# First attention of a two-layer gated network: value product turned round, two router jobs made one

## The chip, the core and the metric

The kernel runs on one core of a Trainium2 chip. Engines work side by side and meet through semaphores: TensorE (PE, with its weight loads as PEld), VectorE (DVE), ScalarE (ACT), GpSimd (POOL) and the queue that issues most DMAs (SP). The metric is the device time of one launch in microseconds; lower is better. "Hi" and "lo" below are the two parts of a float32 number, so that a product of two such numbers takes three fast matrix passes.

## What is computed

x has 16 batches of 100 tokens and 256 columns; the context has 361 rows per batch. Two layers follow each other, each a cross-attention and a mixture of experts. The change touches the first attention and what prepares the first experts:

```python
q = (layernorm(x) @ Wq + bq)            # 16 heads of 64
k, v = ctx @ Wk + bk, ctx @ Wv + bv     # 361 rows
attn = softmax(q @ k.T / 8)             # per head, 100 x 361
out = (attn @ v) @ Wo + bo + layernorm(x)
x = x + tanh(g) * layernorm(out) * gamma + beta
# router of the experts: logits over 8 experts, the best two per token;
# a token's slot in its expert's list = expert's first slot + tokens that chose it before
```

## The kernel before

`attention0` (from line 656) walks over 16 batches in 8 pairs; a pair is 32 steps, one per head, written (even, h) and (odd, h) for the pair's two batches. Each engine has a program of its own, in a fixed order, and no planner reorders it. In step h, TensorE does the scores of head h (`scores_of`, L845 and L846), turns the probabilities of head h-2 (`turn`, L854, three transposes), then the step's side jobs, then the value product of head h-3 (`values`, L866): probabilities, transposed, are the weights (100 columns), the values (64 columns) stream through, and eight heads lie side by side in one bank, 100 tokens x 512. VectorE takes the row maximum (L1022) and copies the turned probabilities (L1029); ScalarE does the exponentials (L958).

Side jobs (`side_jobs0`, L297) are the projections for the coming batch and the rest of the last ones: K and V (L971, L983), Q (L979, L1065), OT (transposes of the scaled outputs), OP (output projection), XT (transposes of the normalised rows), logits, ranks and totals of the router. Each writes the next of three banks, in turn (`RING = 3`, L284). So a job on TensorE waits until the job three places ahead of it has been read (L782). ScalarE reads a bank in the same step; VectorE reads it one step later, behind that step's maximum and copy (the loop from L1107). K is read by both: ScalarE writes the hi part, VectorE the lo part (L1056, two instructions).

The order of the jobs around the change: (even, 10) K, ranks, totals; (even, 11) V; (odd, 9) OP, Q; (odd, 10) K, ranks, totals; (odd, 11) V, Q. After heads 7 and 15, `scale_o` (L1032) on VectorE, at the start of steps 11 and 3, takes inverse sums (L1038) and scales the 100x512 bank into rows (L1041); OT jobs at steps 12 and 4 turn them, ScalarE writes the hi part (L987), VectorE the lo part (L1072). `ranks` multiplies by a triangle of ones, `totals` by all ones, and L1092 adds the totals to `t.base`.

The second attention (from line 1158) has the other form of the value product: values are weights of 32 columns at one of four column positions, probabilities stream through (L1434), inverse sums are spread on GpSimd (L1468) and turned in a job RB (L1390), VectorE multiplies (L1617), ScalarE writes the hi part (L1570) and GpSimd the lo part (L1473).

Of the kernel before, what the change touches and what calls it, by code (L numbers as in the profile page):

```python
# [21 lines left out]
P = 128  # L22
# [3 lines left out]
H = 16  # L26
# [8 lines left out]
E = 8  # L35
# [76 lines left out]
def allocate_persistent(nc, ctx, t):  # L112
# [19 lines left out]
    t.base = sb("next_slot", [S, E])  # L132
    t.slots, t.y_slots = sb("token_slots", [S, B, 2]), sb("token_y_slots", [S, B, 2], U32)
# [8 lines left out]
def prepare(nc, t, dram, inputs):  # L142
    with ExitStack() as ctx:
# [79 lines left out]
        def _(dve):  # L223
# [24 lines left out]
            for e in range(E):  # L248
                dve.memset(t.iota[:, e:e + 1], float(e))
                dve.memset(t.base[:, e:e + 1], float(e * CAP))  # L250
# [38 lines left out]
class Job:  # L289
# [3 lines left out]
    def __init__(self, part, kind, batch, args, step):  # L293
        self.part, self.kind, self.batch, self.args, self.step = part, kind, batch, args, step


def side_jobs0(batch, h, odd):  # L297
# [50 lines left out]
PARTS = ("prologue", "first", "middle", "last", "tail")  # L348
PAIR_OF = {"prologue": 0, "first": 0, "last": PAIRS - 1, "tail": PAIRS}


class Plan:
# [3 lines left out]
    def __init__(self, side_jobs, prologue, act_kinds, dve_kinds, ring=RING, tail=1):  # L356
        self.ring, self.tail = ring, tail
        self.kinds = {"act": act_kinds, "dve": dve_kinds}
        self.jobs, count = [], {"all": 0, "act": 0, "dve": 0}
        for part in PARTS:  # L360
            if part == "last":
                for key in count:
                    count[key] += (PAIRS - 3) * self.per[key]
            before = dict(count)
            for where, (kind, batch, args) in self._listed(part, side_jobs, prologue):
                job = Job(part, kind, batch, args, where)
                job.n, job.n_act, job.n_dve = count["all"], count["act"], count["dve"]
                count["all"] += 1
                count["act"] += kind in act_kinds
                count["dve"] += kind in dve_kinds  # L370
                self.jobs.append(job)
            if part == "middle":
                self.per = {key: count[key] - before[key] for key in count}
                assert self.per["all"] % ring == 0

    def _listed(self, part, side_jobs, prologue):
        if part == "prologue":
            return [(None, j) for j in prologue]
        pair = 1 if part == "middle" else PAIR_OF[part]
        return [((local, h), j)  # L380
                for local in range(self.tail if part == "tail" else 2) for h in range(H)
                for j in side_jobs(local, h, local == 1) if 0 <= 2 * pair + j[1] < B]

    def of(self, part, where=None):
        return [j for j in self.jobs if j.part == part and (where is None or j.step == where)]

    def count(self, part, pair, job, who):

        n = {"act": job.n_act, "dve": job.n_dve}[who] + 1
        if part == "middle":  # L390
            return pair * self.per[who] + (n - self.per[who])

        return n + (PAIRS - 3) * self.per[who] if part in ("last", "tail") and job.part == "middle" else n

    def number(self, part, pair, job):

        return pair * self.per["all"] + (job.n + 1 - self.per["all"]) if part == "middle" else job.n + 1

    def before(self, job):

        k = self.jobs.index(job) - self.ring
        return self.jobs[k] if k >= 0 else None

    def latest(self, part, where, kind, *args):

        if isinstance(where, Job):
            known = self.jobs[:self.jobs.index(where)]
# [248 lines left out]
def attention0(nc, t, dram, inputs):  # L656
# [6 lines left out]
    with ExitStack() as ctx:  # L663
# [11 lines left out]
        def sem(name):  # L675
            return passing(n + name)
# [1945 lines left out]
```

## Time and profile before

| | us |
|---|---|
| median of 3 runs | 1775.83 (1771.05 to 1776.0) |
| the profiled execution | 1771.91 |
| its span, first to last instruction | 1770.2 |
| first score matmul of the first attention | 80.29 |
| first score matmul of its last head | 827.10 |

Busy shares of the span: TensorE 84%, weight loads 78%, VectorE 66%, ScalarE 60%, GpSimd 25%. A busy TensorE isn't one at its peak: its matmuls overlap, so the distance from one start to the next is the cost. The granted clock is 1.00 at 2.4 GHz and 0.50 at 1.2 GHz.

### The profile page before, as it was taken

Reading aid. Unit: us, or ns where it says so; the run is one execution under the profiler, and the core shown is the slowest. Engines: PE = TensorE matmul, PEld = TensorE weight load, DVE = VectorE, ACT = ScalarE, POOL = GpSimd, SP = SyncE. Lnnn points to the kernel's source line nnn. Section 1 sums busy time; section 2 is a strip of 40 time slices with the busy share of each in tenths; the row PEclk is TensorE's granted clock in tenths of the full one; section 3 lists DMA queues with packets and bytes.
Section 4 is the critical chain, followed back from the end, with each engine's and each line's share of the span. In section 5 each row is a group of like instructions: output and inputs, shape, how many; then the busy total and the mean of one; then the engine's idle time right before and its main releaser. Section 6 shows DMA issues by size and latency. Waiting matters only on the chain. (4 is left out here: it accounts for less than half of the span.)

```text
span 1770.2 us, 34342 instructions
## 1 busy us (share of the span) xinstructions
PE 1492.1 (84%) x11776; PEld 1384.4 (78%) x11776; DVE 1160.1 (66%) x2825; ACT 1056.8 (60%) x2626; POOL 445.9 (25%) x466
## 2 busy tenths in 40 slices
PE   1899999999999999998289999513999999839998
PEld 0799888888888888888189999502888888729998
DVE  5577777777777777776344444354677777756665
ACT  3677665656666565653088888401788888722222
POOL 4101111111111111111266656483122221230000
PEclk9899999999999999998599999756899999959999
DMA  5210110011111111000186766213888778332100
GB/s 149 88 33 33 38 37 34 10 37 33 37 38 37 38 37 38 6 6 6 48 285 223 244 236 209 76 54 79 163 140 159 139 139 146 60 115 86 52 25 19
DMA packets 100336, 151.87 MB, mean 86 GB/s; under 512 B 25942, under 2 KB 86942, under 8 KB 99878
## 3 DMA queue, kind: packets, MB, share of 16 engines
q1 hardware_dynamic: 96070, 143.11, 30.5%
q0 software_dynamic: 4096, 6.57, 1.4%
q8 instruction: 97, 1.59, 0.4%
q14 instruction: 73, 0.60, 0.1%
HBM read 124.24 MB, written 41.91 MB: 94 GB/s over the span
## 5 line engine op out<-in xcount | busy, mean ns | idle before, releaser
L958 ACT ACTIVATE a_probs<-a_ps_scores,a_minus_max 100x361 f32<-100x361 f32 x256 | 144.1, 563 | 164.6 <-DVE a_minus_max L1022 161.4
L1022 DVE TENSOR_REDUCE a_minus_max<-a_ps_scores 100x1 f32<-100x361 f32 x256 | 135.9, 531 | 144.3 <-PE a_ps_scores L846 141.0
L1584 DVE TENSOR_REDUCE a_minus_max<-a_ps_scores 100x1 f32<-100x361 f32 x256 | 133.1, 529 | 75.6 <-PE a_ps_scores L1410 73.9
L866 PEld LDWEIGHTS a_ps_o<-a_values,a_probsT 121*100 121x100 f32 x1536 | 174.3, 174 | 7.6 <-issue 1.2
L866 PE MATMUL a_ps_o<-a_values,a_probsT 121*100 121x64 f32 x1536 | 178.4, 254 | 1.4 <-issue 1.1
L1056 DVE SCALAR_TENSOR_TENSOR a_keys<-a_ps_ring,bias_cols,a_keys 64x362 fp32r<-64x362 f32 x256 | 152.2, 595 | 20.7 <-ACT a_keys L971 15.3
L1514 ACT ACTIVATE a_probs<-a_ps_scores,a_minus_max 100x361 f32<-100x361 f32 x256 | 146.8, 575 | 22.4 <-DVE a_minus_max L1584 21.5
L103 PE MATMUL a_ps_ring<-a_wv_hi,a_ctxT_hi 128*121 128x512 f32 (+1 forms) x288 | 120.7, 419 | 31.9 <-DVE a_keys L1056 31.4
L971 ACT ACTIVATE a_keys<-a_ps_ring,bias_cols 64x362 fp32r<-64x362 f32 x256 | 141.9, 554 | 5.8 <-PE a_ps_ring L105 1.7
L979 ACT ACTIVATE a_queries_high<-a_ps_ring,bq_scaled 64x200 fp32r<-64x200 f32 (+1 forms) x288 | 116.1, 403 | 33.5 <-PE a_ps_ring L105 29.7
L103 PE MATMUL a_ps_ring<-a_ctxT_hi,a_wk_hi 128*128 128x362 f32 x320 | 119.5, 373 | 8.0 <-DVE a_keys L1056 5.1
L1419 PE MATMUL a_ps_probsT<-identity,a_probs 100*121 100x100 f32 x768 | 120.5, 265 | 3.1 <-DVE a_probsT L1590 3.0
L1419 PEld LDWEIGHTS a_ps_probsT<-identity,a_probs 100*121 100x121 f32 x768 | 115.7, 186 | 7.1 <-issue 5.8
L854 PE MATMUL a_ps_probsT<-identity,a_probs 100*121 100x100 f32 x768 | 118.9, 263 | 0.0
L1029 DVE COPY a_probsT<-a_ps_probsT 121x300 f32<-121x300 f32 x256 | 117.7, 460 | 1.8 <-PE a_ps_probsT L854 1.8
L854 PEld LDWEIGHTS a_ps_probsT<-identity,a_probs 100*121 100x121 f32 x768 | 117.0, 185 | 0.2
L2457 ACT ACTIVATE e_hidden<-e_ps_hidden,bias_cols 128x400 f32<-128x400 f32 x72 | 42.8, 594 | 119.6 <-PE e_ps_hidden L105 105.1
L1410 PE MATMUL a_ps_scores<-a_keys_stacked,a_queries_stacked 128*100 128x362 f32 x256 | 96.6, 378 | 17.2 <-DMA a_keys_stacked<-keys_scratch 11.2
L104 PE MATMUL a_ps_ring<-a_wv_lo,a_ctxT_hi 128*121 128x512 f32 (+1 forms) x288 | 109.0, 379 | 0.0
L105 PE MATMUL a_ps_ring<-a_wv_hi,a_ctxT_lo 128*121 128x512 f32 (+1 forms) x288 | 108.5, 377 | 0.0
L104 PE MATMUL a_ps_ring<-a_ctxT_lo,a_wk_hi 128*128 128x362 f32 x320 | 106.9, 334 | 0.0
L105 PE MATMUL a_ps_ring<-a_ctxT_hi,a_wk_lo 128*128 128x362 f32 x320 | 105.7, 330 | 0.0
(369 smaller groups left out, 4663.7 us busy)
## 6 DMA issues: line engine op xcount, KB each, us to landing
e_w_raw<-in_moe_w_dram SPq DMA_DIRECT2D x80, 512.0 KB, 6.4
a_keys_stacked<-keys_scratch SPq DMA_DIRECT2D x96, 181.0 KB
moe_x_scratch<-in_ctxT_dram SPq DMA_DIRECT2D x16, 1008.0 KB
a_ctx_raw<-in_ctxT_dram SPq DMA_DIRECT2D x33, 361.0 KB, 7.8
e_gate<-gates_scratch SPq DMA_DIRECT2D x4, 1600.0 KB, 7.3
keys_scratch<-a_kT_hi SPq DMA_DIRECT2D x16, 362.0 KB, 8.0
keys_scratch<-a_kT_lo SPq DMA_DIRECT2D x16, 362.0 KB, 8.7
e_x_rows<-moe_x_scratch SPq DMA_DIRECT2D x20, 256.0 KB, 2.8
```

The costliest lines, as they stand in the source:

```text
L103: pe.matmul(out, left[0], right[0], start=first, stop=False)
L104: pe.matmul(out, left[0], right[1], start=False, stop=False)
L105: return pe.matmul(out, left[1], right[0], start=False, stop=last)
L854: ins = pe.transpose(t_ps[h % 2][0:KR, k * S:(k + 1) * S], probs[h % 4][:, k * KR:(k + 1) * KR], t.ident[0:S, 0:S])
L866: ins = pe.matmul(o_ps[0:S, at:at + dv], pT[h % 2][:, k, :], V[:, k, h, :], start=k == 0, stop=k == KT - 1)
L958: act.activation(probs[h % 4][:, 0:SC], s_ps[h % 2][0:S, 0:SC], ACT.Exp, bias=minus_max[:, h % 4:h % 4 + 1], accum_out=row_sum[:, local, h ...
L971: ins = act.activation(keys[rows, 2 * c + side, :], bank[rows, 0:CM], ACT.Identity, bias=biases["K"][rows, c:c + 1])
L1022: dve.tensor_reduce(minus_max[:, h % 4:h % 4 + 1], s_ps[h % 2][0:S, 0:SC], AX.X, ALU.max, negate=True).then_inc(neg_max, 1)
L1056: ins = dve.scalar_tensor_tensor(out=keys[HALF[1 - side], 2 * c + side, :], in0=bank[rows, 0:CM], scalar=biases["K"][rows, c:c + 1], in1=k ...
L1419: ins = pe.transpose(t_ps[h % 2][0:KR, k * S:(k + 1) * S], probs[h % 4][:, k * KR:(k + 1) * KR], t.ident[0:S, 0:S])
L1514: act.activation(probs[h % 4][:, 0:SC], s_ps[score_bank(local, h)][0:S, 0:SC], ACT.Exp, bias=minus_max[:, h % 4:h % 4 + 1], accum_out=row_ ...
L1584: dve.tensor_reduce(minus_max[:, h % 4:h % 4 + 1], s_ps[score_bank(local, h)][0:S, 0:SC], AX.X, ALU.max, negate=True).then_inc(neg_max, 1)
```

## The change

The first attention takes over the second one's form, with two column halves: a pair of heads shares one 128-row bank, the even head in rows 0 to 63 and the odd one in rows 64 to 127. Value products run only in even steps, for two heads at once, 12 instructions of 64-column weights with 100 columns streaming. The turned probabilities get four buffers. The output comes out transposed (128x400 for eight heads). OT goes; RB turns the spread inverse sums at steps 2 and 10; ScalarE copies them to `o_flat`, VectorE multiplies (steps 3 and 11), ScalarE writes hi at steps 4 and 12, GpSimd lo. Totals go; `ranks` adds a second matmul over `seen`, a running sum on VectorE. Logits move from step 2 to 1, ranks from 10 to 8, choosing experts from 5 to 4, placing from 11 to 9, sharing out from 12 to 10, the scatter from 12 to 10. The job list is now written out for all pairs, which gives waits on the same counts. Buffers for the router's transposes and for `y_slots` move, and one small instruction goes from the map of the experts.

```diff
@@ side_jobs0
-    if h == 4:
-        jobs.append(("OT", prev, (1,)))
-    if h == 12:
-        jobs.append(("OT", batch, (0,)))
+    if h == 1:
+        jobs.append(("logits", older, ()))
+    if h == 2:
+        jobs.append(("RB", prev, (1,)))
+    if h == 10:
+        jobs.append(("RB", batch, (0,)))
     if h >= 2 and h % 2 == 0:
         jobs.append(("K", nxt, (h // 2 - 1,)))
...
-    if h == 2:
-        jobs.append(("logits", older, ()))
-    if h == 10:
+    if h == 8:
         jobs.append(("ranks", older, ()))
-        jobs.append(("totals", older, ()))
@@ attention0
-        pT = [sb(f"probsT{k}", [KR, KT, S]) for k in range(2)]
+        pT = [sb(f"probsT{k}", [KR, KT, S]) for k in range(4)]
-        SPLIT_AT, LANG_AT, CHOOSE_AT, RANKS_AT, SCATTER_AT = 14, 3, 5, 10, 12
+        SPLIT_AT, LANG_AT, CHOOSE_AT, RANKS_AT, SCATTER_AT, HIGH_AT = 14, 2, 4, 8, 10, 4
@@ tensor
+                elif j.kind == "RB":
+                    pe.wait_ge(wide_ready, 2 * b + j.args[0] + 1)
+                    for c in range(hpo // 2):
+                        ins = pe.transpose(bank[:, c * S:(c + 1) * S],
+                                           inv_wide[:, 2 * c:2 * c + 2, :].rearrange("s h v -> s (h v)"),
+                                           t.ident[0:S, 0:S])
                 elif j.kind == "OP":
+                    pe.wait_ge(o_low, 2 * (b + 1))
...
                 elif j.kind == "ranks":
                     pe.wait_ge(routing.hits, b + 1)
-                    ins = pe.matmul(bank[0:S, 0:E], routing.earlier[:], routing.both[:], start=True, stop=True)
-                elif j.kind == "totals":
-                    ins = pe.matmul(bank[0:S, 0:E], routing.all_ones[:], routing.both[:], start=True, stop=True)
+                    pe.matmul(bank[0:S, 0:E], routing.earlier[:], routing.both[:], start=True, stop=False)
+                    ins = pe.matmul(bank[0:S, 0:E], routing.all_ones[:], routing.seen[:], start=False, stop=True)
...
             def values(name, pair, local, h):
                 pe.wait_ge(copied, G(pair, local, h) + 1)
-                if h % hpo == 0:
+                if h % hpo == 1:
...
-                at = (h % hpo) * dv
+                at = (h % hpo) // 2 * S
                 for k in range(KT):
-                    ins = pe.matmul(o_ps[0:S, at:at + dv], pT[h % 2][:, k, :], V[:, k, h, :],
-                                    start=k == 0, stop=k == KT - 1)
+                    for side, rows in enumerate(HALF):
+                        g = h - 1 + side
+                        ins = pe.matmul(o_ps[rows, at:at + S], V[:, k, g, :], pT[g % 4][:, k, :],
+                                        start=k == 0, stop=k == KT - 1)
                 ins.then_inc(av, 1)
@@ gpsimd
+                    if h in (0, hpo) and (b := half_of(name, pair, local, h)) is not None:
+                        pool.wait_ge(inv_ready, b + 1)
+                        pool.tensor_copy(inv_wide[:], row_inv[:, :, None].to_broadcast([S, hpo, dv]))\
+                            .then_inc(wide_ready, 1)
+                    if h in (HIGH_AT, HIGH_AT + hpo) and (b := half_of(name, pair, local, h)) is not None:
+                        pool.wait_ge(o_high, b + 1)
+                        pool.tensor_tensor(oT_half(1, b), o_flat[:], oT_half(0, b).bitcast(F32), ALU.subtract)\
+                            .then_inc(o_low, 1)
@@ scalar
+                elif j.kind == "RB":
+                    wait(act, o_low, 2 * b + j.args[0])
+                    ins = act.copy(o_flat[:], bank[:, 0:hpo // 2 * S])
...
+                        act.wait_ge(o_scaled, b + 1)
+                        act.copy(oT_half(0, b), o_flat[:]).then_inc(o_high, 1)
@@ vector
+            def invert_sums(b):
+                dve.wait_ge(exped, hpo * (b + 1))
+                dve.reciprocal(row_inv[:], row_sum[:, b // 2 % 2, b % 2 * hpo:(b % 2 + 1) * hpo]).then_inc(inv_ready, 1)
+            def scale_o(name, pair, local, h, b):
+                dve.wait_ge(av, hpo // 2 * (b + 1))
+                rb = plan.latest(name, pair, (local, h), "RB")
+                dve.wait_ge(job_act, plan.count(rb, "act"))
+                dve.tensor_tensor(o_flat[:], o_ps[:, 0:hpo // 2 * S], o_flat[:], ALU.mult).then_inc(o_scaled, 1)
...
                 elif j.kind == "ranks":
-                    ins = dve.tensor_tensor(routing.rank[:], bank[0:S, 0:E], t.base[:], ALU.add)
-                elif j.kind == "totals":
-                    dve.tensor_tensor(t.base[:], t.base[:], bank[0:S, 0:E], ALU.add).then_inc(job_dve, 1)
-                    dve.wait_ge(job_dve, plan.count(name, pair, j, "dve"))
+                    dve.tensor_tensor(routing.rank[:], bank[0:S, 0:E], t.first_slot[:], ALU.add).then_inc(job_dve, 1)
+                    dve.wait_ge(job_dve, plan.count(j, "dve"))
+                    dve.tensor_tensor(routing.seen[:], routing.seen[:], routing.both[:], ALU.add)
                     return
```

## Rows read from the trace of the kernel before

**Rows 1.** The page, part 2: granted TensorE clock in 40 slices of the span.
```profile
PEclk9899999999999999998599999756899999959999
```

**Rows 2.** Windows: stretch, length, busy PE, PEld, DVE, ACT, POOL, clock, DMA share, GB/s.
```profile
454.50:553.47 98.97, 91.94 (x666) 85.17 (x664) 72.96 (x190) 62.93 (x159) 16.67 (x23) 0.95 0.10 34
454.50:501.10 46.60, 43.70 (x319) 40.59 (x318) 34.87 (x92) 27.29 (x71) 7.06 (x12) 0.96 0.11 36
...
159.20:204.30 45.10, 42.19 (x319) 39.41 (x318) 34.90 (x92) 27.34 (x71) 7.29 (x12) 1.00 0.11 37
484.32:491.09 6.77, 4.35 (x21) 3.53 (x19) 4.04 (x13) 1.50 (x4) 2.83 (x5) 0.75 0.01 2
493.61:496.18 2.57, 2.57 (x20) 2.26 (x19) 1.94 (x4) 1.77 (x5) 0.21 (x1) 1.00 0.19 52
533.64:541.76 8.12, 5.71 (x26) 4.92 (x25) 4.04 (x13) 1.89 (x5) 3.98 (x6) 0.60 0.00 0
544.47:547.74 3.27, 3.27 (x27) 2.86 (x25) 3.02 (x9) 2.35 (x6) 0.00 (x0) 1.00 0.01 3
```

**Rows 3.** Waits of TensorE, 80 to 830 us: total, times, longest.
```profile
PE a_ps_ring L103 <- DVE a_keys L1056: 39.4, 26, 2.4
```

**Rows 4.** Timeline of TensorE: start, us, what, and idle time before it.
```profile
487.59 0.78 PE L103 MATMUL a_ps_ring<-a_wv_hi,a_ctxT_hi 128*121 128x512 f32 x1 [2.42 <-DVE a_keys L1056]
...
510.41 0.36 PE L103 MATMUL a_ps_ring<-xnormT_hi,a_wq_hi 128*128 128x200 f32 x1 [1.00 <-DVE a_keys L1056]
```

**Rows 5.** Timeline of VectorE in step (even, 11), which began at 484.32.
```profile
484.79 0.69 DVE L1041 TENSOR_TENSOR a_o_rows<-a_ps_o,a_row_inv 100x512 f32<-100x512 f32 x1
485.40 0.52 DVE L1022 TENSOR_REDUCE a_minus_max<-a_ps_scores 100x1 f32<-100x361 f32 x1
...
486.33 1.20 DVE L1056 SCALAR_TENSOR_TENSOR a_keys<-a_ps_ring,bias_cols,a_keys 64x362 fp32r<-64x362 f32 x2
```

**Rows 6.** Timeline of TensorE, steps (even, 0) to (even, 2).
```profile
455.13 0.41 PE L103 MATMUL a_ps_ring<-a_ctxT_hi,a_wk_hi 128*128 128x362 f32 x1
...
456.21 0.66 PE L866 MATMUL a_ps_o<-a_values,a_probsT 121*100 121x64 f32 x6
456.68 0.39 PE L845 MATMUL a_ps_scores<-a_keys,a_queries_high 128*100 128x362 f32 x1
...
457.31 0.29 PE L103 MATMUL a_ps_ring<-xnormT_hi,a_wq_hi 128*128 128x100 f32 x1
...
458.00 0.70 PE L866 MATMUL a_ps_o<-a_values,a_probsT 121*100 121x64 f32 x6
...
460.35 0.25 PE L103 MATMUL a_ps_ring<-router_w_hi,q_xT_hi 128*100 128x12 f32 x1
...
460.90 0.72 PE L866 MATMUL a_ps_o<-a_values,a_probsT 121*100 121x64 f32 x6
```

**Rows 7.** Timeline of TensorE in the second attention, around a value block.
```profile
1312.02 0.46 PE L1419 MATMUL a_ps_probsT<-identity,a_probs 100*121 100x100 f32 x3
1312.41 0.72 PE L1434 MATMUL a_ps_o<-a_probsT,a_values 121*32 121x100 f32 x24
1313.06 0.41 PE L1410 MATMUL a_ps_scores<-a_keys_stacked,a_queries_stacked 128*100 128x362 f32 x1
```

**Rows 8.** Groups by line and shape, 1300 to 1500 us: count, busy, mean ns, idle before.
```profile
L1434 PE MATMUL a_ps_o<-a_probsT,a_values 121*32 121x100 f32 x984 | 29.6, 253 | 1.0 <-ACT a_probsT L1521 0.7
```

**Rows 9.** Timeline of VectorE at the start of a pair, which began at 454.50.
```profile
455.66 0.86 DVE L1065 SCALAR_TENSOR_TENSOR a_queries_low<-a_ps_ring,bq_scaled,a_queries_high 64x200 fp32r<-64x200 f32 x2 [1.91 <-ACT a_queries_high L979]
456.55 0.37 DVE L1081 TENSOR_TENSOR q_xT_lo<-a_ps_ring,q_xT_hi 128x200 fp32r<-128x200 f32 x1
```

**Rows 10.** Groups by line and shape in the second attention, 1300 to 1500 us.
```profile
L1473 POOL TENSOR_TENSOR a_oT_lo<-a_o_flat,a_oT_hi 128x400 fp32r<-128x400 f32 x10 | 10.5, 1048 | 79.2 <-ACT a_oT_hi L1570 79.2
L1468 POOL COPY a_inverse_wide<-a_row_inv 100x512 f32<-100x512 f32 x11 | 6.7, 610 | 0.0
L1617 DVE TENSOR_TENSOR a_o_flat<-a_o_and_sums,a_ps_ring 128x400 f32<-128x400 f32 x10 | 5.6, 560 | 0.0
```

More of the change, by code:

```diff
@@ L289, with __init__ @@
 class Job:
-    def __init__(self, part, kind, batch, args, step):
-        self.part, self.kind, self.batch, self.args, self.step = part, kind, batch, args, step
+    def __init__(self, pair, kind, batch, args, step):
+        self.pair, self.kind, self.batch, self.args, self.step = pair, kind, batch, args, step
 def side_jobs0(batch, h, odd):
@@ L376, in _listed @@
-    def _listed(self, part, side_jobs, prologue):
-        if part == "prologue":
+        self.jobs, n_act, n_dve = [], 0, 0
+        for pair in range(-1, PAIRS + 1):
+            for where, (kind, batch, args) in self._listed(pair, side_jobs, prologue):
+                job = Job(pair, kind, batch, args, where)
+                job.n, job.n_act, job.n_dve = len(self.jobs), n_act, n_dve
+                n_act += kind in act_kinds
+                n_dve += kind in dve_kinds
+                self.jobs.append(job)
@@ L387, in count, with of @@
[L387 to L397, printed above, removed]
+    def of(self, name, pair, where=None):
+        pair = -1 if name == "prologue" else pair
+        return [j for j in self.jobs if j.pair == pair and (where is None or j.step == where)]
@@ L399, in before, with count, number, latest @@
+    def count(self, job, who):
+        return {"act": job.n_act, "dve": job.n_dve}[who] + 1
+    def number(self, job):
+        return job.n + 1
     def before(self, job):
-        k = self.jobs.index(job) - self.ring
-        return self.jobs[k] if k >= 0 else None
-    def latest(self, part, where, kind, *args):
+        return self.jobs[job.n - self.ring] if job.n >= self.ring else None
+    def latest(self, name, pair, where, kind, *args):
         if isinstance(where, Job):
-            known = self.jobs[:self.jobs.index(where)]
+            known = self.jobs[:where.n]
@@ L408, in latest @@
         else:
-            known = [j for j in self.jobs if PARTS.index(j.part) < PARTS.index(part)
-                     or j.part == part and (j.step is None or j.step < where)]
+            pair = -1 if name == "prologue" else pair
+            known = [j for j in self.jobs if j.pair < pair or j.pair == pair and (j.step is None or j.step < where)]
         return [j for j in known if j.kind == kind and j.args[:len(args)] == args][-1]
@@ L1115, in part @@
                         copy_turned(pair, *back)
-                    for j in plan.of(name, steps(name)[n_step - 1]) if n_step else ():
+                    if h in (0, hpo) and (b := half_of(name, pair, local, h)) is not None:
+                        invert_sums(b)
+                    for j in plan.of(name, pair, steps(name)[n_step - 1]) if n_step else ():
                         read(name, pair, j)
@@ L1281, in store_keys @@
                 b, k = 2 * pair + batch, batch % 2
-                last = [j for j in plan.of(name) if j.kind == "K" and j.batch == batch][-1]
-                wait_apart(sp, (job_dve, plan.count(name, pair, last, "dve")),
+                last = [j for j in plan.of(name, pair) if j.kind == "K" and j.batch == batch][-1]
+                wait_apart(sp, (job_dve, plan.count(last, "dve")),
                            (kx_in[k], KX_LOADS * (pair + batch // 2)))
@@ L1867, in make @@
         step, against, along, one = self.step, self.against, self.along, slice(0, 1)
-        step(dve, 1, dve.scalar_tensor_tensor(out=self.rows[:], in0=t.iota[:], scalar=-float(CAP), in1=t.base[:],
-                                              op0=ALU.mult, op1=ALU.add))
         dve.wait_ge(self.made, CAP // TILE + NT)
-        step(dve, 2, dve.tensor_tensor(self.over[:], against(self.rows, CAP // TILE), along(self.steps, E),
+        step(dve, 1, dve.tensor_tensor(self.over[:], against(t.counts, CAP // TILE), along(self.steps, E),
```

218 lines of the change are left out of this document (95 added, 123 removed).

## Prediction

> **What bounds the kernel now.** I read the clock line of the page first, then the windows, the waits of TensorE, and the timelines of TensorE and VectorE in the steps that the windows single out. The first attention runs from 80.29 to 827.10 us, nearly half the time, with a clock line of mostly 9 [rows 1]. A pair of batches takes 98.97 us; TensorE is busy 91.94 of it, VectorE 72.96, ScalarE 62.93, GpSimd 16.67 [rows 2]. So TensorE sets the pace, and what counts is its start-to-start distance and its stops.
>
> The stops have one place. Step (even, 11) takes 6.77 us at a mean clock of 0.75, while (even, 13), with the same kind of job, takes 2.57 at 1.00; (odd, 11) takes 8.12 at 0.60 against 3.27 at 1.00 for (odd, 13) [rows 2]. In (even, 11) TensorE waits 2.42 us for the lo part of K, and its next matmul, at the lower level of 1.2 GHz, lasts 0.78 [rows 4]. The wait comes from the ring: ranks and totals follow K(10), so V(11) needs the bank of K(10), three jobs before, and VectorE reads that bank only in step 11, behind the scaling, the maximum and the copy: it ends 3.21 us into the step [rows 5]. 39.4 us of waits are of this sort, 26 times [rows 3]. The clock falls in these steps: batch 2, with the same jobs as the later even ones, stays at 1.00 and takes 45.10 us, while batch 8 takes 46.60 at 0.96 [rows 2], so a fall costs 1.5 there. Not every stop does it: behind the 1.00 us stop of step (odd, 3) the next matmul lasts 0.36, not twice that [rows 4].
>
> **The change, part by part** (1.00 clock unless said).
>
> *Removed: the stop at step 11.* In the new order (even, 8) has K, ranks; (even, 9) OP; (even, 10) RB, K; (even, 11) V. V(11) then needs the bank of OP(9), read in step 10; in the odd batch V(11) needs Q(9), Q(11) needs RB(10), which ScalarE reads. No job at step 11 needs a bank that VectorE still holds. Gain: 6.77 - 2.57 = 4.20 for the even batches 4 to 14 (6), 4.20 - 1.5 = 2.7 for batch 2, and 8.12 - 3.27 = 4.85 for the odd batches 3 to 13 (6; batch 15 projects nothing ahead): 25.2 + 2.7 + 29.1 = 57.0 us.
>
> *Removed: smaller stops.* The 1.00 us at (odd, 3) [rows 4] goes, since Q(3) then needs RB(2). The rest of the stops in a pair, at totals, ranks, OT(4) and K(8), I put at 1.2 us: 39.4 less 13 x 2.42 and 6 x 1.00 leaves 1.9 us for other waits on K in six pairs [rows 3, 4], 0.3 a pair, and the router jobs of step (odd, 10) have two more of the half-microsecond kind, an estimate. 6 pairs x 2.2 = 13 us.
>
> *Value products.* Before: six instructions in 456.68 - 456.21 = 0.47 us per head [rows 6], 0.94 for two. After: twelve for two heads, 64-column weights, 100 columns streaming. The nearest rows are the second attention's: 24 instructions, same 100 columns and rows, with 32-column weights in four positions, take 1313.06 - 1312.41 = 0.65 us, while each lasts 253 ns [rows 7, 8]. That is 27 ns apiece, so they do overlap. If weight columns set it (24 x 32 = 12 x 64), the block takes 0.65; the other bound is three times 0.47 less the overlap, 1.0 us, if two halves stream one after the other (100 columns against 64: 6 x 2 x 0.47/6 x 100/64 = 1.47 is the far end, but there the 100-column weights ruled, not the streaming). Low bound 0.50, if the streaming of two halves overlaps wholly. I take 0.65, the row with equal total weight columns. Entry: from the transposes' start 1312.02 to 1312.41 are 0.39 us [rows 7], where three transposes otherwise give 0.24; other entries there are shorter, so 0.10. Together 0.75, gain 0.19 per two heads, x 128 = 24.3 us. Range of the block: 1.0 would lose 45 us against this, 0.50 would win 19.
>
> The row shows a small cost at the entry. The Trainium skill, "TensorEngine Tiling (Array Packing)", Tiling Modes, Key Properties, states that a change of tiling mode drains TensorE, which speaks against halves used for one block in every second step. The trace agrees that there is something (0.10 here) but not that it is dear; with whole drains at the entry and exit the sum would lose the 24 us.
>
> *OT against RB.* Four transposes each, twice a batch; equal on TensorE. VectorE loses a 0.69 scaling [rows 5] for one of 0.56 [rows 10] and a subtraction of 128x400, some 1.4 us a batch. ScalarE gains a copy of that size per half batch, 0.56 by the nearest row [rows 10]; with 62.93 of 98.97 us busy [rows 2] it has room. GpSimd gains 0.61 and 1.05 per half [rows 10], and has 80 us idle in a pair. New waits: RB on TensorE behind GpSimd's spread, two steps after it was asked for; queued behind it are K and the values of that step. Hidden by the two steps (over 4 us against 0.20 + 0.61). OP waits for GpSimd's lo part: asked for in step 4, done by 5, needed in 9. VectorE's scaling waits for ScalarE's copy of RB and for the last value product, which it waited for before; behind it are the next maximum and K's lo part. The scatter's DMA issues on GpSimd now stand ahead of the inverse root of step 10; VectorE wants that root only at the end of step 11, so nothing. Cover gone, each of these would cost up to 1 us per half batch.
>
> *New stops.* The ring is one job shorter, so other jobs meet VectorE. (1) (even, 2): RB needs the bank of K(0), then K needs that of Q(1). VectorE starts a pair late, since it first waits for ScalarE's Q of step (odd, 15): its last read of the old pair ends at 456.92, 2.42 us in [rows 9]. TensorE's steps there get shorter. Steps 0 and 1 become 0.63 (scores and turns, 457.31 - 456.68) + 1.08 (K, 456.21 - 455.13) + 0.75 = 2.46, and 0.63 + 0.69 (half Q, 458.00 - 457.31) + 0.55 (logits, 460.90 - 460.35) = 1.87 [rows 6]. So RB is reached at 4.96. VectorE: 2.9 (its late end, half a microsecond more because the step before is shorter), maximum and copy 0.93 [rows 5], inverse 0.2, again 0.93, K's lo part 1.20: 6.2. RB waits 1.2. Then VectorE has 0.93 and the half Q, 0.7 (0.86 for a whole one [rows 9]): 7.8, against RB's end at 6.5: 1.3 more. 2.6 us per even batch. (2) (even, 8): ranks needs Q(7), read some 2.2 into the step, and is reached at 0.63 + 1.08: 0.5. (3) (odd, 2): K needs K(0): 0.65. (4) (odd, 10): K needs OP(9), read by 1.95, reached at 0.92: 1.0. (5) (odd, 6): VectorE late from the choosing: 0.5. Even 3.1 x 7 = 21.7, odd 2.15 x 6 = 12.9: 34.6 us.
>
> *Clock at (even, 2).* Two stops with only transposes between, 2.6 us together, look like the 2.42 us that brought 1.2 GHz in all even batches but one. I let it fall: 7 x 1.5 = 10.5 us.
>
> *Tail and rest.* The closing chain is a little longer (ScalarE and GpSimd in turn) and router steps are earlier: 0. The map of the experts loses one 0.2 us instruction.
>
> **Sum**, against the profiled execution's 1771.91 (span 1770.2): -57.0 - 13.0 - 24.3 + 34.6 + 10.5 = -49.2, so 1722.7. The median of the runs, 1775.83, lies 3.9 above that execution, so I say 1724.
>
> **Rivals.**
> - *The clock stays up at (even, 2)*: 10.5 less, 1713. For it: batch 2's 1.00 and a pair of stops parted by RB. Chance 0.25.
> - *The halves stream one after the other*: block 1.0, 45 more, 1768. For it: nothing but the 100-column length; against it the 27 ns apiece [rows 7]. 0.14.
> - *VectorE becomes the bound*: it idles 98.97 - 72.96 = 26 us of a pair [rows 2]; if that idle time, spent waiting for TensorE's order, shrinks by only a third, a pair takes about 72.96 - 2.8 + 26 = 96, and the gain is 6.5 x 3 = 20: 1752. For it the late start of the pair [rows 9]. 0.12.
> - *Slower: each instruction in one half waits for the end of the one in the other.* One lasts 253 ns [rows 8], 12 give 3.0 us per two heads instead of 0.65: 128 x 2.35 = 300 more, about 2023. It decides from a block of 0.65 + 49/128 = 1.03 us, 32 ns more per instruction. Against it rows 7. 0.07.
>
> Forecast 0.42. Range: from 1692 (clock up and block 0.50) to 1768 (halves in turn). **Chances**: this kernel's measurement can tell about 0.3% (5.3 us) from no change. Faster: forecast, clock, VectorE and a good half of the halves, 0.87; same 0.05, where the halves' rival is a bit dearer; slower 0.08.
>
> **What would show it.** Right: no wait at step 11, steps (even, 11) of about 2.1 us; value blocks of 12 at 0.65 us; a stop of 1.2 and one of 1.3 us in (even, 2), the clock at 0.50 behind it; a pair of about 91 us. Wrong: a value block over 1.0 us; waits of RB or OP for GpSimd; the pair above 96 us; a stop of more than 2 us in another step, which would show that the new order of banks only moved it.

## Result, and the profile after

| | before | after |
|---|---|---|
| median of 4 runs each, us | 1773.76 (1771.05 to 1776.0) | 1724.44 (1721.18 to 1728.87) |
| ratio, with 95% interval | | 0.9724 [0.9696, 0.9752] |
| the profiled execution, us | 1771.91 | 1724.04 |
| up to the first score matmul | 80.3 | 80.8 |
| from there to the last head's score matmul | 746.8 | 702.5 |
| from there to the first work of the experts on TensorE | 54.0 | 49.1 |
| all behind that | 889.1 | 889.9 |

Medians and ranges are over all runs of a kernel; one run, the 1811.2 us of the version with the router's old places, was a slow one, and the ratio of that version leaves it out.

The first attention gives 44.3 us, its tail 4.9; the rest takes back 1.3. The clock line of the page after reads 9 all through the stage, as in [rows 1]; the falls in it are too short for its slices of 43 us, and the windows below show them:

```profile
PEclk9899999999999999997699999656999999959999
```

Windows of the changed kernel, with the columns of [rows 2]: (even, 2), (even, 3), (even, 11), (odd, 6), (odd, 11), and then the pair of the same two batches as in [rows 2].

```profile
437.68:444.58 6.90, 4.72 (x30) 3.72 (x29) 3.30 (x9) 4.67 (x13) 0.13 (x1) 0.73 0.22 83
444.58:448.11 3.53, 3.53 (x14) 2.97 (x13) 2.77 (x5) 1.08 (x5) 0.00 (x0) 0.56 0.00 0
467.51:469.64 2.13, 2.13 (x14) 1.81 (x12) 2.06 (x6) 1.21 (x4) 0.96 (x3) 1.00 0.22 60
493.94:498.59 4.65, 2.64 (x25) 2.11 (x23) 4.42 (x12) 3.41 (x10) 0.88 (x2) 1.00 0.00 0
511.91:514.69 2.78, 2.78 (x20) 2.48 (x18) 2.67 (x7) 1.66 (x5) 0.81 (x2) 1.00 0.00 0
433.36:525.55 92.19, 86.26 (x664) 75.36 (x664) 71.45 (x186) 65.23 (x163) 23.45 (x31) 0.96 0.11 36
```

Step 11 is whole: 6.77 us became 2.13, and 8.12 became 2.78, both at 1.00 with TensorE busy throughout. The fall of the clock is now in (even, 2) and (even, 3), and (odd, 6) has a stop of its own. A pair takes 92.19 us instead of 98.97.

The largest waits of TensorE for a bank, 80 to 790 us (total, times, longest), beside [rows 3]:

```profile
PE a_ps_ring L103 <- DVE a_keys L1064: 14.9, 13, 2.0
PE a_ps_ring L801 <- DVE a_keys L1064: 7.8, 7, 1.1
PE a_ps_ring L103 <- DVE a_queries_low L1073: 7.5, 7, 1.1
PE a_ps_ring L103 <- DVE a_xn_plus_bo L1080: 5.0, 7, 0.8
PE a_ps_ring L822 <- DVE a_queries_low L1073: 3.1, 7, 0.4
```

Five rows, 38.3 us, and VectorE at the end of each; RB waits for GpSimd only once, 0.5 us in the stage's closing. L801 is RB at (even, 2) and L822 is ranks at (even, 8); the rows of L103 are K at (odd, 6) and (odd, 2), K at (even, 2), and K at (odd, 10). TensorE's timeline (start, us, what, idle time before it) of (even, 2), of (odd, 6), and of a value block that is followed by the next scores:

```profile
439.64 0.56 PE L801 MATMUL a_ps_ring<-identity,a_inverse_wide 100*128 100x100 f32 x4 [1.11 <-DVE a_keys L1064]
441.27 0.67 PE L103 MATMUL a_ps_ring<-a_ctxT_hi,a_wk_hi 128*128 128x362 f32 x1 [1.07 <-DVE a_queries_low L1073]
...
496.75 0.43 PE L103 MATMUL a_ps_ring<-a_ctxT_hi,a_wk_hi 128*128 128x362 f32 x1 [2.01 <-DVE a_keys L1064]
...
503.39 0.74 PE L863 MATMUL a_ps_o<-a_probsT,a_values 121*64 121x100 f32 x12
504.05 0.41 PE L839 MATMUL a_ps_scores<-a_keys,a_queries_high 128*100 128x362 f32 x1
```

The two stops of (even, 2) are there at nearly the forecast's sizes (1.2 and 1.3), with a K matmul of 0.67 us behind them, the lower level of 1.2 GHz; at 1.00 the one in (odd, 6) lasts 0.43. The value block takes 504.05 - 503.39 = 0.66. Two narrower windows show the end of the same block, first its last six instructions and then its last two:

```profile
503.69 0.43 PE L863 MATMUL a_ps_o<-a_probsT,a_values 121*64 121x100 f32 x6
...
503.87 0.26 PE L863 MATMUL a_ps_o<-a_probsT,a_values 121*64 121x100 f32 x2
```

So the instructions come in pairs, 0.09 us from pair to pair, and the scores begin 0.18 us behind the start of the last pair.

The wait of 2.01 us in (odd, 6) is the surprise. VectorE and GpSimd just before it show where it comes from:

```profile
492.85 0.16 DVE L607 FIND_INDEX8 q_index<-q_top,q_logit 100x8 uint32<-100x8 f32 x1
493.05 1.06 DVE L608 CAST q_index_f<-q_index 100x2 f32<-100x2 uint32 x1
494.14 0.18 DVE L609 TENSOR_TENSOR q_hit<-iota,q_index_f 100x16 f32<-100x16 f32 x1
...
495.49 0.59 DVE L1064 SCALAR_TENSOR_TENSOR a_keys<-a_ps_ring,bias_cols,a_keys 64x362 fp32r<-64x362 f32 x1
```

```profile
493.03 1.05 POOL L927 TENSOR_TENSOR a_oT_lo<-a_o_flat,a_oT_hi 128x400 fp32r<-128x400 f32 x1 [11.74 <-ACT a_oT_hi L1011]
```

Choosing the experts (L607 to L609 are a part of it) now belongs to step 4 and stands on VectorE ahead of K(4)'s lo part, whose end is what K(6) waits for. In the midst of it a cast of 100x2 numbers takes 1.06 us, where the same cast in the even batches takes 0.17. It ends 0.03 us behind GpSimd's lo part, which began 0.02 us before it.

### The profile page after: what moved, and what is told of

Same layout as the page of the kernel before. It is cut to its first block and busy times, and to the rows that moved or that the text cites. A ratio compares the mean times of both kernels' runs of the same rounds, so it can differ in the third digit from the quotient of the medians.

```text
span 1722.3 us, 34468 instructions
## 1 busy us (share of the span) xinstructions
PE 1453.1 (84%) x11780; PEld 1310.6 (76%) x11780; DVE 1144.8 (66%) x2793; ACT 1075.2 (62%) x2658; POOL 500.8 (29%) x531
## 5 line engine op out<-in xcount | busy, mean ns | idle before, releaser
L103 PE MATMUL a_ps_ring<-a_ctxT_hi,a_wk_hi 128*128 128x362 f32 x320 | 123.1, 385 | 33.4 <-DVE a_keys L1064 18.0
L103 PE MATMUL a_ps_ring<-a_wv_hi,a_ctxT_hi 128*121 128x512 f32 (+1 forms) x288 | 117.9, 409 | 0.6 <-DVE a_kT_lo L1611 0.3
L104 PE MATMUL a_ps_ring<-a_wv_lo,a_ctxT_hi 128*121 128x512 f32 (+1 forms) x288 | 105.5, 366 | 0.0
L105 PE MATMUL a_ps_ring<-a_wv_hi,a_ctxT_lo 128*121 128x512 f32 (+1 forms) x288 | 104.8, 364 | 0.0
L863 PE MATMUL a_ps_o<-a_probsT,a_values 121*64 121x100 f32 x1536 | 97.9, 264 | 1.8 <-DVE a_probsT L1037 1.7
L839 PE MATMUL a_ps_scores<-a_keys,a_queries_high 128*100 128x362 f32 x256 | 97.6, 381 | 0.0
```

The source lines that it names most:

```text
L103: pe.matmul(out, left[0], right[0], start=first, stop=False)
L104: pe.matmul(out, left[0], right[1], start=False, stop=False)
L105: return pe.matmul(out, left[1], right[0], start=False, stop=last)
```

## Experiments

Three questions. Which part of the change gives the 49 us: the order of the banks or the value product? What makes the value block 0.66 us? And what do the new stops cost, with the clock that falls behind them? My theory was the one of the prediction: the order frees step 11, and new stops take back about half of it. The rivals were that the value product pays and the order only moves the stops, and that the stops cost little beyond their own length.

### The order of the banks alone

The kernel before, with ranks and totals as two products into one bank, read together; the job list is written out for all pairs, as in the change.

```diff
@@ side_jobs0
-        jobs.append(("totals", older, ()))
...
@@ tensor
                 elif j.kind == "ranks":
-                    ins = pe.matmul(bank[0:S, 0:E], routing.earlier[:], routing.both[:], start=True, stop=True)
-                elif j.kind == "totals":
-                    ins = pe.matmul(bank[0:S, 0:E], routing.all_ones[:], routing.both[:], start=True, stop=True)
+                    pe.matmul(bank[0:S, 0:E], routing.earlier[:], routing.both[:], start=True, stop=True)
+                    ins = pe.matmul(bank[0:S, E:2 * E], routing.all_ones[:], routing.both[:], start=True, stop=True)
```

> The kernel before, with ranks and totals in one job of one bank (both products kept, read by VectorE in one go) and the job list written out for all pairs; values, OT and all step numbers as before. My theory (the order of banks): V(11) of the even batch now needs the bank of OP(9), so its 2.42 us wait and the low clock behind it go, 4.2 us; in the odd batch V(11) is free and Q(11) needs K(10), which VectorE ends 3.2 us into the step while TensorE comes at 2.1: 1.1 us are left of the excess of 4.85. Sum 6 x 4.2 + 2.7 + 6 x 3.75 = 50 us, so about 1724. Rival (the value form is what pays, the wait at step 11 only moves to the next job on VectorE's list): under 15 us, above 1758.

Measured: 1724.41 us (1720.34 to 1725.98), ratio 0.9704 [0.9676, 0.9732]. Its windows: the pair, (even, 11), (odd, 11); then its waits for K; then the wait in (odd, 11).

```profile
434.47:525.40 90.93, 87.73 (x665) 81.64 (x664) 73.04 (x190) 62.60 (x159) 16.75 (x23) 1.00 0.11 37
464.09:466.66 2.57, 2.57 (x20) 2.25 (x19) 2.38 (x6) 1.43 (x4) 0.79 (x2) 1.00 0.02 6
509.09:513.87 4.78, 3.49 (x27) 2.85 (x25) 4.51 (x15) 1.64 (x5) 0.79 (x2) 1.00 0.00 0
```

```profile
PE a_ps_ring L103 <- DVE a_keys L1037: 18.3, 26, 1.3
```

```profile
512.64 0.36 PE L103 MATMUL a_ps_ring<-xnormT_hi,a_wq_hi 128*128 128x200 f32 x1 [1.29 <-DVE a_keys L1037]
```

One small job less in the ring gives as much as the whole change. The waits for K fall from 39.4 us [rows 3] to 18.3, 21 us, but the pair gains 8.04 us, six of them 48. Most of the rest is the low clock, which is gone: the pair is at 1.00 all through. At (even, 11) the step is what (even, 13) was, 2.57 us [rows 2]. So the mechanism of the forecast's largest term holds, and it doesn't need the value product. The job list that is written out does nothing by itself: batches 0 and 1, which have no router jobs, take 34.5 and 44.4 us here as in the kernel before.

### The change without its order of router jobs

Logits at step 2, ranks and totals at 10, choosing at 5, scatter at 12, as before; the totals' product is made and read but not used, since the running sum does its work. In the second version the scatter is put ahead of the lo part on GpSimd.

```diff
@@ side_jobs0
-    if h == 1:
+    if h == 2:
         jobs.append(("logits", older, ()))
...
-    if h == 8:
+    if h == 10:
         jobs.append(("ranks", older, ()))
+        jobs.append(("totals", older, ()))
@@ attention0
-        SPLIT_AT, LANG_AT, CHOOSE_AT, RANKS_AT, SCATTER_AT, HIGH_AT = 14, 2, 4, 8, 10, 4
+        SPLIT_AT, LANG_AT, CHOOSE_AT, RANKS_AT, SCATTER_AT, HIGH_AT = 14, 3, 5, 10, 12, 4
```

> The changed kernel with the router's places of before: logits at step 2, ranks and a totals job (its product read into a scratch tile, not used) at 10, choosing at 5, scatter at 12. My theory: value blocks of 0.67 us stay (24 us gained against before), but V(11) waits for K(10) again, some 2 us with the clock at 0.50 behind it, and K(10) of the odd batch waits for OP: 1750 to 1758. Rival (the value form alone brings the gain): about 1724.

> The run with the old router places (1788 us), but on GpSimd the two scatter DMAs of step 12 stand ahead of the output's lo part, not behind it. My theory for its miss (my sum put it at 1750 to 1758): in step 12 GpSimd waits for ScalarE's hi part, the scatter behind it goes out some 5 us later than before the change, VectorE's normalised rows wait for its landing, and the XT job at steps 15 for these rows; steps 15 and 0 of both batches are 7.7 us a pair longer than in the changed kernel. With the order swapped most of that goes: 6 x 7 = 42 us less, 1740 to 1755. Rival (a fuller GpSimd and VectorE at steps 14 and 15, whatever the order): above 1775.

Measured: 1788.09 us (1782.65 to 1811.2), ratio 1.0071 [1.0041, 1.0101], for the first: a miss by 30 us, on the other side of the kernel before. With the scatter first: 1756.19 (1755.62 to 1759.45), ratio 0.9895 [0.9865, 0.9924], just above the range I gave. The waits of TensorE for a bank, of the first and then of the second:

```profile
PE a_ps_ring L103 <- DVE a_keys L1068: 46.6, 46, 1.9
PE a_ps_ring L814 <- DVE a_keys L1068: 15.9, 7, 3.3
PE a_ps_ring L814 <- DVE xnorm_rows L1158: 13.1, 8, 3.5
```

```profile
PE a_ps_ring L103 <- DVE a_keys L1068: 43.4, 40, 1.9
...
PE a_ps_ring L814 <- DVE xnorm_rows L1158: 3.4, 1, 3.4
```

L814 is XT, the turning of the normalised rows at step 15 of a batch. The first row of each list holds the stop that the change had removed: with the router's jobs back at step 10, V(11) waits 1.94 us for K(10) in all thirteen batches from 2 to 14, in both versions. GpSimd and VectorE of the first version:

```profile
545.92 0.73 POOL L943 TENSOR_TENSOR x_rows<-x_rows,a_xn_plus_bo 100x256 f32<-100x256 f32 x1
...
550.44 1.07 POOL L931 TENSOR_TENSOR a_oT_lo<-a_o_flat,a_oT_hi 128x400 fp32r<-128x400 f32 x1 [3.79 <-ACT a_oT_hi L1015]
551.71 1.12 POOL L637 DMA_INDIRECT moe_x_scratch<-xnorm_rows,q_slot  x1 [0.20 <-issue]
```

```profile
556.26 1.93 DVE L1158 TENSOR_SCALAR xnorm_rows<-x_rows,a_mean_var,a_rstd 100x256 f32<-100x256 f32 x1 [1.63 <-DMA moe_x_scratch<-xnorm_rows,q_slot]
```

The scatter copies the normalised rows out, so VectorE may not write the next ones until it has landed. It is issued by GpSimd, in order, and there the new lo part stands ahead of it and waits 3.79 us for ScalarE's hi part. So the scatter, ready at 546.65, goes out at 551.71, VectorE stands still for its landing, and XT is late. The scaling itself then takes 1.93 us instead of 0.41, since it now runs beside GpSimd's lo part of the context (1.72 us). Its group in the first version and in the second (150 to 860 us; count, busy, mean ns, idle time before):

```profile
L1158 DVE TENSOR_SCALAR xnorm_rows<-x_rows,a_mean_var,a_rstd 100x256 f32<-100x256 f32 x15 | 18.8, 1253 | 28.9 <-DMA moe_x_scratch<-xnorm_rows,q_slot 28.9
```

```profile
L1158 DVE TENSOR_SCALAR xnorm_rows<-x_rows,a_mean_var,a_rstd 100x256 f32<-100x256 f32 x16 | 6.6, 412 | 7.4 <-DMA moe_x_scratch<-xnorm_rows,q_slot 3.7 <-POOL a_rstd L912 3.0
```

Putting the scatter first is worth 1788.09 - 1756.19 = 32 us, for both effects together. My forecast said that moving the scatter costs nothing. That holds only because the change moved it to step 10, out of the way of the work that the change itself adds.

The four corners, as differences in the medians to the kernel before in the same set of runs: order alone -51, value product alone (scatter first) -19, both, as in the change, 1724.44 - 1773.76 = -49. Some 20 us of what the parts give by themselves are lost when they come together. No run here divides them. The main places where the change is slower than the value product alone are the ones of its new stops: (even, 2) and (even, 3) take 10.4 us together instead of 7.2 (9.7 in two of seven batches), and (odd, 6) 4.7 instead of 2.4.

### The value product with its halves in turn

```diff
@@ values
-                for k in range(KT):
-                    for side, rows in enumerate(HALF):
+                for side, rows in enumerate(HALF):
+                    for k in range(KT):
```

> The changed kernel with the two loops of the value product swapped: six instructions of the one column half, then six of the other. If the overlap needs neighbours in different halves, the six of one half follow each other at the distance of 100 streamed columns, some 83 ns (transposes with 100 columns stand 80 ns apart): block 1.0 us instead of 0.67, 128 x 0.33 = 42 us more, 1766. If the loading of weight columns alone sets the block: 0.67 and 1724.

Measured: 1747.31 us (1746.84 to 1747.79, two runs), ratio 0.9841 [0.9807, 0.9874]; between the two expectations. TensorE's timeline of a block:

```profile
403.90 0.96 PE L863 MATMUL a_ps_o<-a_probsT,a_values 121*64 121x100 f32 x12
404.78 0.41 PE L839 MATMUL a_ps_scores<-a_keys,a_queries_high 128*100 128x362 f32 x1
```

The same twelve instructions take 0.88 us here and 0.66 when neighbours lie in different halves. 128 x 0.22 = 28 us; the medians differ by 22.9, and some stops behind the longer blocks are shorter (1.74 instead of 2.01 us at (odd, 6)). So the block's speed is due to the overlap of the two halves, and they overlap better when they alternate. With six of one half after six of the other an instruction with 64 columns of weights takes 73 ns, against 0.47/6 = 78 for the old 100-column ones [rows 6].

### Taking the new stops away

Four edits of the changed kernel. Choosing one step later:

```diff
-        SPLIT_AT, LANG_AT, CHOOSE_AT, RANKS_AT, SCATTER_AT, HIGH_AT = 14, 2, 4, 8, 10, 4
+        SPLIT_AT, LANG_AT, CHOOSE_AT, RANKS_AT, SCATTER_AT, HIGH_AT = 14, 2, 5, 8, 10, 4
```

> The changed kernel with the choosing of experts on VectorE in step 5, as before the change, instead of 4. My theory: K(4)'s lo part is then read ahead of the ten small router instructions, the 2.02 us wait of K(6) in the odd batches goes: 6 x 2.0 = 12 us less, 1712. Rival (VectorE is simply full in the odd batches): the wait turns up at (odd, 8) or (odd, 10) and the time stays at 1724.

Measured: 1715.04 us (1711.69 to 1718.7), ratio 0.9653 [0.9626, 0.9679]. Its waits for K, and the entry of a value block:

```profile
PE a_ps_ring L103 <- DVE a_keys L1064: 8.6, 20, 0.6
```

```profile
491.63 0.33 PE L104 MATMUL a_ps_ring<-a_ctxT_lo,a_wk_hi 128*128 128x362 f32 x1
491.80 0.33 PE L105 MATMUL a_ps_ring<-a_ctxT_hi,a_wk_lo 128*128 128x362 f32 x1
492.06 0.73 PE L863 MATMUL a_ps_o<-a_probsT,a_values 121*64 121x100 f32 x12
```

The 2.0 us are gone from (odd, 6), and stops of at most 0.6 take their place; the largest is at (even, 8), a step that is now 0.8 us longer. That is why 9 us are won and not 12. A value block begins 0.26 us behind the matmul before it, where matmuls of K are 0.17 apart.

The hi and lo parts one step later, choosing left where it is:

```diff
-        SPLIT_AT, LANG_AT, CHOOSE_AT, RANKS_AT, SCATTER_AT, HIGH_AT = 14, 2, 4, 8, 10, 4
+        SPLIT_AT, LANG_AT, CHOOSE_AT, RANKS_AT, SCATTER_AT, HIGH_AT = 14, 2, 4, 8, 10, 5
```

> The changed kernel with the hi and lo parts of the output one step later (5 and 13). In the odd batches GpSimd's lo part (1.05 us) stood beside a small cast on VectorE, which took 1.05 us instead of 0.17. My theory (the two engines exclude each other there, and this made most of what my estimate of the K(6) wait lacked): the cast takes 0.17 and the wait falls from 2.02 to 1.1: 6 x 0.9 = 5 us less, 1719, unless the lo part now meets another such instruction. Rival (the cast's length is chance): 2.02 stays.

Measured: 1717.83 us (1713.85 to 1720.24), ratio 0.9678 [0.9651, 0.9704]. The group of the cast in the changed kernel and then in this one (count, busy, mean ns, idle time before), and this one's waits:

```profile
L608 DVE CAST q_index_f<-q_index 100x2 f32<-100x2 uint32 x14 | 8.3, 592 | 0.5
```

```profile
L608 DVE CAST q_index_f<-q_index 100x2 f32<-100x2 uint32 x15 | 2.5, 169 | 0.5
```

```profile
PE a_ps_ring L812 <- DVE a_keys L1064: 12.5, 7, 1.8
PE a_ps_ring L103 <- DVE a_keys L1064: 11.1, 20, 1.1
```

Nothing in the cast is changed, only what GpSimd does beside it, and it takes 169 ns each time. K(6)'s wait is 1.1 instead of 2.0 us: so about 0.9 of the stop was the cast held up by GpSimd, and the rest, which the edit before this one removed too, the choosing's new place. The Trainium skill, "SBUF — State Buffer", "SBUF: two separate sides", says that VectorE, in its two-port modes or with two inputs in SBUF, and GpSimd exclude each other for a whole instruction; the cast's 1.06 us beside GpSimd's 1.05 agree with it. The cast has one input, so only the first of the two cases can hold for it, and no trace shows the mode that it ran in. That the time came out at the expected 1719 is in part luck. At step 13 of the odd batches the lo part now stands on GpSimd ahead of the inverse root for the normalised rows; VectorE waits 1.66 us for that root (at 525.36), and TensorE waits at XT (L812, 12.5 us). So the odd batches together take 9 us more than in the change. TensorE comes to (even, 2) later for it: RB's wait shrinks from 1.1 to 0.5 us or less, in three of seven even batches the clock stays at 1.00, and the even batches take 14 us less.

VectorE reads the last jobs of a pair in the next pair's step 0, behind that step's maximum and copy, instead of ahead of them:

```diff
@@ vector
+                    if n_step == 0 and name != "first":
+                        for j in plan.of(name, pair - 1, (1, H - 1)):
+                            read(name, pair - 1, j)
...
-                    if n_step == len(steps(name)) - 1:
+                    if n_step == len(steps(name)) - 1 and name == "tail":
```

> The changed kernel, but VectorE reads the jobs of step (odd, 15) behind the maximum and copy of the next pair's first step, as in all other steps, and not at the end of the pair. My theory (the late start of the pair causes RB's wait): RB's 1.11 us wait at (even, 2) goes, K's of about 1.1 stays, since it needs Q(1), read in the same step; with one wait left the clock stays at 1.00: 7 x (1.1 + 3.4) = 31 us less, 1693; if the clock falls all the same, 1716. Rival (the load of VectorE, not its late start): 1724.

Measured: 1709.8 us (1708.57 to 1710.48), ratio 0.964 [0.962, 0.9661]. Its waits:

```profile
PE a_ps_ring L103 <- DVE a_keys L1064: 14.8, 13, 2.0
PE a_ps_ring L103 <- DVE a_queries_low L1073: 7.5, 7, 1.1
```

RB's row is gone (7.8 us), K's at (even, 2) stays, and the time lies between my two sums. 14.6 us are won for 7.8 of waiting. In four of seven pairs (even, 2) stays at 1.00 and takes 4.4 us, in three the clock falls and it takes 5.7 to 5.9, where the change had 6.90 each time. So a part of the stops' price was the low clock (2.8 us a pair by the steps, see below, and not the 3.4 that I had written). Some of it is given back: in five of six pairs it falls in (odd, 6) instead, which then takes 5.5 to 6.1 us at a mean of 0.72 to 0.83, against 4.65 at 1.00 in the change, behind a stop of the same 2.0 us.

K ahead of RB at step 2:

```diff
@@ side_jobs0
-    if h == 2:
-        jobs.append(("RB", prev, (1,)))
...
     if h >= 2 and h % 2 == 0:
         jobs.append(("K", nxt, (h // 2 - 1,)))
+    if h == 2:
+        jobs.append(("RB", prev, (1,)))
```

> The changed kernel with K ahead of RB in step 2. The wait for K(0)'s bank stays, now in front of K; RB then needs the bank of Q(1), which VectorE reads while K runs. My theory (only the order of banks makes the stops at (even, 2)): 1.1 us stay, the second wait shrinks from 1.07 to under 0.2: 7 x 1 = 7 us less; if the clock then stays at 1.00 there, 7 x 3.4 more: 1693 to 1717. Rival (VectorE's own load sets the step): no change, 1724.

Measured: 1723.98 us (1720.48 to 1727.66), ratio 0.9714 [0.9685, 0.9743]; a miss. At (even, 2) the waits are 1.1 and at most 0.4 us, nearly as expected, and the even batches take 16 us less. But I hadn't followed the edit into the odd batches, which lose as much. There Q(3) comes three jobs behind, and now that is K(2), which VectorE still holds:

```profile
491.00 0.36 PE L103 MATMUL a_ps_ring<-xnormT_hi,a_wq_hi 128*128 128x200 f32 x1 [2.07 <-DVE a_keys L1064]
```

This run also bears out the reading of the cast: the shifted steps part it from GpSimd's lo part in four of the six odd batches from 3 to 13, where it takes 0.17 us and K(6) waits at most 1.0, while in batches 11 and 13 it takes 1.06 and K(6) waits 2.0.

The three edits together (choosing later, late reads moved, K ahead of RB), and then the same with K ahead of RB in even batches alone:

> The changed kernel with all three edits: choosing at step 5, K ahead of RB in step 2, no late start of a pair. My theory: in (even, 2) 0.5 us of waiting are left and the clock stays up, the K(6) wait is gone, against 0.9 us more at step 8 of the even batches: 7 x (2.2 - 0.5 + 3.4) + 9 = 45 us less, 1680. Rival (each edit moves its wait to another job on VectorE's list): above 1700.

> As the run with all three edits (1700 us), but K stands ahead of RB in step 2 of the even batches alone. My theory: K first in the odd batches made Q(3) need the bank of K(2), a wait of 2.07 us at (odd, 3); with RB first there it is 0.44 us at (odd, 2) again: 6 x 1.6 = 10 us less, 1690. Rival (the wait belongs to VectorE's list, and moves once more): 1700.

Measured: 1700.35 us (1699.28 to 1703.49), ratio 0.9592 [0.9569, 0.9614], 20 us above my sum and on the rival's side, with the 2.07 us at (odd, 3) in it; and 1691.78 (1689.58 to 1692.37), ratio 0.9527 [0.95, 0.9554]. Of the last one the window of the pair, and its largest waits for a bank outside the closing of the stage:

```profile
417.62:504.63 87.01, 83.92 (x665) 73.24 (x664) 70.33 (x186) 65.12 (x163) 23.42 (x31) 1.00 0.12 38
```

```profile
PE a_ps_ring L103 <- DVE a_keys L1066: 8.5, 20, 0.6
...
PE a_ps_ring L103 <- DVE a_xn_plus_bo L1082: 5.0, 7, 0.8
```

In the middle pairs no stop is above 0.8 us, and the clock is at 1.00. This version is 33 us below the change and 84 below the kernel before. An even batch takes 42.0 us instead of 45.5 and an odd one 45.0 instead of 46.7, though stops of up to 0.8 us are left.

## Why the prediction was right, and where its terms were off

The time was right to a microsecond (1724 forecast, 1724.44), and the steps below show how much of that was its terms and how much errors that met. The last microsecond is luck: 1722.7 and the 3.9 us between profiled execution and median make 1726.6, not 1724. The gain is the fairer measure: 49.2 us by the sum, 49.3 in the medians, 47.9 in the profiled executions. In us per pair, each forecast term is that of a full pair in the middle of the stage:

| | forecast | measured |
|---|---|---|
| stops at step 11, low clock in them | -9.05 | -9.10 |
| value blocks, 16 | -3.04 | -3.2 |
| new stops | +5.25 | +5.76 |
| low clock behind (even, 2) | +1.5 | +2.8 |
| smaller stops, and all else | -2.2 | -3.04 |
| sum | -7.54 | -6.78 |

Measured means: for step 11 the change of the step's length, less the 0.44 us that an odd step loses since its value block is gone (-4.64 + 0.44 and -5.34 + 0.44, the 0.44 from steps without stops such as (even, 9), 3.99 to 3.55). For the blocks, 0.44 off in an odd step and 0.24 more in an even one, 0.20 a pair of steps, 16 of them. For the new stops, 1.11 + 1.07 + 0.44 in the even and 0.44 + 0.69 + 2.01 in the odd batch. For the clock, (even, 2) and (even, 3) against the version without low clock, less the waits: 6.90 - 2.18 - 3.27 and 3.52 - 2.13. The last line is what is left to the measured 98.97 - 92.19.

*The stop at step 11* (-57.0 in all): right, place, cause and size. V(11) waits for nothing, and the job order alone brings it about.

*Value blocks* (0.65 forecast, 0.66 measured, entry 0.10 and 0.09): right, and so was the choice of the row with equal weight columns among bounds of 0.50 and 1.0. The halves' rival falls: to stream one after the other they must be issued so, and even then a block takes 0.88, not 1.0. The rival of each instruction waiting for the other half (3.0) falls by the 0.66. The Trainium skill, "TensorEngine Tiling (Array Packing)", Tiling Modes, Key Properties, speaks of a drain at each change of mode. The trace shows a price on both sides: 0.09 us at the entry, and inside the 0.66 another 0.1 at the exit. There the scores begin 0.18 us behind the last pair of value matmuls (504.05 - 503.87), while the pairs stand 0.09 apart. So going into the halves and out again costs some 0.2 us, as much as a block wins in the end; my 0.10 was for the entry alone, and the exit was a part of the 0.65 us that I took from the second attention. That these times are a drain, no run shows.

*New stops* (34.6 forecast, 38.3 by the waits): right in place, and four of the five within 0.3 us a stop. The one that failed is (5): "(odd, 6): VectorE late from the choosing: 0.5", measured 2.0. I had put a round half microsecond on it without adding up what stands ahead of K(4)'s lo part. Choosing was moved into that step, and that is the step where GpSimd's new lo part runs too, which holds VectorE's cast for 0.9 us. The same GpSimd term was costed by its own idle time ("80 us idle in a pair"), that is, by what it could bear, and not by what its running does to VectorE. Over six pairs this is 6 x 1.5 = 9 us. The other ones, each measured up to 0.3 smaller, give some 5.5 back. By its letter one of the prediction's signs of being wrong came true here, a stop of more than 2 us in another step (2.01). But that the order had only moved the stop is not what it shows: step 11 lost 9.1 us a pair, and the versions with choosing at step 5 lose the new stop and keep that gain.

*Clock at (even, 2)* (10.5): the fall was forecast and came, so the rival "the clock stays up" falls. Its price was taken from a fall at a mean of 0.75 over 6.77 us; at step 2 two steps are touched, 0.73 over 6.90 and 0.56 over 3.53. By these windows TensorE is at the lower level for 3.4 us in the one case (6.77 x 0.25 x 2) and for 6.8 in the other (6.90 x 0.27 x 2 + 3.53 x 0.44 x 2), twice as long, and 2.8 is about twice 1.5.

*Smaller stops* (-13.0): too small, about -18 by the remainder. These 5 us pay for over a third of the 13 by which the two terms above were too small. I can't divide it: the jobs that went (OT, totals) and the stops beside them aren't apart.

*VectorE becomes the bound* (1752): it didn't. The pair stayed under 96 us, and TensorE is busy 86.26 of 92.19. But every wait in the list is for VectorE.

*Tail 0*: it gave 4.9 us. With the router's steps at their old places the stretch takes 54.1 us, both times, as it did before (54.0), and 49.6 with only the choosing put back. So the earlier router steps of the last batches shorten the closing chain, and the choosing isn't what does it; logits, ranks and placing weren't tried apart.

*The scatter "nothing"*: right for the change as it is, for a reason that I hadn't seen; at its old place, behind GpSimd's new lo part, it cost 32 us.

Per full pair the forecast was 0.8 us too hopeful, 4.9 in the stage, and the tail's 4.9 made that good. The profiled execution was forecast at 1722.7 and took 1724.04. So: mechanisms right, two sizes wrong by a factor of two to four, and a sum that was closer than its parts.

## What to carry to other kernels

Where jobs write a small ring of banks in turn, the order of the jobs, and even their number, decides which reader each one meets: write down for every job the bank that it needs and when that is read, for even and odd steps alike, before moving one. One job less was worth as much here as the whole rewriting, and one swap that mended a step broke another. When a new instruction goes on an engine with idle time, ask what stands behind it in that engine's order (here a scatter, and in one edit an inverse root) and which other engine's instruction it runs beside (here a cast, six times longer); its own busy time says neither.

## What the runs showed of the hardware that I had not expected

- Two column halves of TensorE overlap best when neighbouring instructions lie in different halves: 12 instructions of 64-column weights with 100 columns streaming took 0.66 us alternating and 0.88 one half after the other. Going into the halves and out of them again cost some 0.2 us, half of it at each end.
- A VectorE cast of 100x2 numbers took 0.17 us by itself and 1.06 beside a GpSimd subtraction of 128x400 (1.05 us) that began just before it. In the version with the router's old places a scaling of 100x256, else 0.41 us, took 1.60 to 1.93 in nine of fifteen cases, beside a GpSimd instruction of 1.72.
- The clock doesn't follow from the length of one stop: 2.0 us in (odd, 6) left it at 1.00 in the change and brought it down in five of six pairs of the version with the late reads moved; two stops of 1.1 us with only four transposes between them brought it down to 0.50 in all seven pairs; and the 1.3 us at (odd, 11) with the order alone left it up in all six.
